# Second layer's attention: heads turned in pairs, with a projection between, and queries ahead of values

### Which function is being tuned?

```
q = w8a8_linear(x, wq, bq)                 # 8-bit quantized rows, scales applied after
k = cond @ wk.T + bk
v = cond @ wv.T + bv
scores = einsum("bhnd,bhld->bhnl", q, k) / sqrt(32) + mask
attn = softmax(scores)
o = einsum("bhnl,bhld->bhnd", attn, v)
out = w8a8_linear(o, wo, bo)               # added to x
```

### What was edited?

The lists of TensorE, of ScalarE and of the ring are put in another order. Within a group, two heads are turned, then a projection runs, then the other two heads are turned; ScalarE copies the first two, takes the exponentials, copies the projection, and then copies the other two. The second key projection of a group goes ahead of the outputs. In the third group the queries of the next sequence go ahead of its first values, and they are turned right after the output projection, ahead of the second values. The last group's heads stay in one piece. VectorE's and GpSimd's lists are as they were.

```diff
--- before.py
+++ after.py
@@ -1508,10 +1508,11 @@
         for b in range(B):
             n, more, before = b + 1, b + 1 < B, b > 0
             turned = lambda g: [("t", b, GH * g + j) for j in range(GH)]
-            order += turned(0) + [("k", n, 0)] * more + [("or", b - 1)] * before + [("k", n, 1)] * more
-            order += turned(1) + [("k", n, 2)] * more + [("x", n)] * more + [("oq", b - 1)] * before + [("k", n, 3)] * more
-            order += turned(2) + [("v", n, 0)] * more + [("q", n)] * more + [("o", b - 1)] * before + [("v", n, 1)] * more
-            order += [("qT", n)] * more + turned(3) + [("v", n, 2)] * more
+            first, second = lambda g: turned(g)[0:2], lambda g: turned(g)[2:4]
+            order += first(0) + [("k", n, 0)] * more + second(0) + [("or", b - 1)] * before + [("k", n, 1)] * more
+            order += first(1) + [("k", n, 2)] * more + second(1) + [("x", n)] * more + [("oq", b - 1)] * before + [("k", n, 3)] * more
+            order += first(2) + [("q", n), ("v", n, 0)] * more + second(2) + [("o", b - 1)] * before + [("qT", n), ("v", n, 1)] * more
+            order += first(3) + second(3) + [("v", n, 2)] * more
         order += [("or", B - 1), ("oq", B - 1), ("o", B - 1)]
         R = Ring(k, "a1_ring", [k.bank[4], k.bank[5], k.bank[7]], order)
 
@@ -1589,8 +1590,8 @@
                         nc.tensor.matmul(s_bank[j][0:S, 0:T], qT[b % 2][lane, g, :], kT[b % 2][lane, g, :], start=True, stop=True) \
                             .then_inc(scored, 1)
 
-                def turn_heads(b, g):
-                    for j in range(GH):
+                def turn_heads(b, g, heads):
+                    for j in heads:
                         h = GH * g + j
                         pe.wait_ge(exped, head(b, g, j) + 1)
                         pe.wait_ge(*R.free("t", b, h))
@@ -1649,40 +1650,45 @@
                 for b in range(B):
                     n, more, before = b + 1, b + 1 < B, b > 0
                     scores(b, 1)
-                    turn_heads(b, 0)
+                    turn_heads(b, 0, (0, 1))
                     if more:
                         keys(n, 0)
+                    turn_heads(b, 0, (2, 3))
                     if before:
                         turn_back(b - 1)
-                    outputs(b, 0)
                     if more:
                         keys(n, 1)
+                    outputs(b, 0)
 
                     scores(b, 2)
-                    turn_heads(b, 1)
+                    turn_heads(b, 1, (0, 1))
                     if more:
                         keys(n, 2)
+                    turn_heads(b, 1, (2, 3))
+                    if more:
                         turn_tokens(n)
                     if before:
                         turn_outputs(b - 1)
-                    outputs(b, 1)
                     if more:
                         keys(n, 3)
+                    outputs(b, 1)
 
                     scores(b, 3)
-                    turn_heads(b, 2)
+                    turn_heads(b, 2, (0, 1))
                     if more:
+                        queries(n)
                         values(n, 0)
-                        queries(n)
+                    turn_heads(b, 2, (2, 3))
                     if before:
                         project_out(b - 1)
+                    if more:
+                        turn_queries(n)
+                        values(n, 1)
                     outputs(b, 2)
+
                     if more:
-                        values(n, 1)
-                        turn_queries(n)
                         scores(n, 0)
-
-                    turn_heads(b, 3)
+                    turn_heads(b, 3, range(GH))
                     if more:
                         values(n, 2)
                     outputs(b, 3)
@@ -1910,8 +1916,8 @@
                         act.activation(p[g % 2][j][:], p[g % 2][j][:], ACT.Exp, bias=nm[:, b % 2, h:h + 1], scale=-1.0,
                                        accum_out=ls[:, b % 2, h:h + 1]).then_inc(exped, 1)
 
-                def copy_heads(b, g):
-                    for j in range(GH):
+                def copy_heads(b, g, heads):
+                    for j in heads:
                         h = GH * g + j
                         act.wait_ge(*R.full("t", b, h))
                         act.copy(pt[j][:].rearrange("p c s -> p (c s)"), R.bank("t", b, h)[:, 0:3 * S]) \
@@ -1938,26 +1944,32 @@
                 exponentials(0, 0)
                 for b in range(B):
                     n, more = b + 1, b + 1 < B
-                    copy_heads(b, 0)
+                    copy_heads(b, 0, (0, 1))
                     exponentials(b, 1)
                     if more:
                         copy_keys(n, 0)
+                    copy_heads(b, 0, (2, 3))
+                    if more:
                         copy_keys(n, 1)
 
-                    copy_heads(b, 1)
+                    copy_heads(b, 1, (0, 1))
                     exponentials(b, 2)
                     if more:
                         copy_keys(n, 2)
+                    copy_heads(b, 1, (2, 3))
+                    if more:
                         copy_keys(n, 3)
 
-                    copy_heads(b, 2)
+                    copy_heads(b, 2, (0, 1))
                     exponentials(b, 3)
                     if more:
                         copy_values(n, 0)
+                    copy_heads(b, 2, (2, 3))
+                    if more:
+                        copy_queries(n)
                         copy_values(n, 1)
-                        copy_queries(n)
-
-                    copy_heads(b, 3)
+
+                    copy_heads(b, 3, range(GH))
                     if more:
                         exponentials(n, 0)
                         copy_values(n, 2)
```

### Where does the old version spend its time?

One profiled execution on the slowest core, in us unless ns is written; L12 is line 12 of the kernel. 1 busy time (PEld: TensorE's weight loads), 2 busy tenths in 40 slices (PEclk: granted clock), 3 DMA queues, 4 the chain that ended last, 5 costly groups with the idle time before them and its releaser, 6 DMA issues. The chain is left out here.

```text
span 2493.3 us, 30147 instructions
## 1 busy us (share of the span) xinstructions
PE 2377.4 (95%) x10329; PEld 1284.9 (52%) x10329; DVE 1345.9 (54%) x3448; ACT 786.8 (32%) x2069; POOL 733.4 (29%) x728
## 2 busy tenths in 40 slices
PE   8999999989999998999979999989999899999899
PEld 4455455656356555555555565544444344444454
DVE  5544344126111324667667767676664355555797
ACT  1134344303011113555541010231110255655433
POOL 3655455204100004321133433320000165665200
PEclk9999999999999998999959999889999899999799
DMA  6026200014275533110043222450000321111100
GB/s 193 1 80 227 79 17 8 0 52 135 89 286 207 202 133 87 49 38 30 1 154 129 92 76 101 164 195 6 4 9 5 110 59 46 55 47 29 37 13 15
DMA packets 93678, 203.31 MB, mean 82 GB/s; under 512 B 18580, under 2 KB 37428, under 8 KB 91864
## 3 DMA queue, kind: packets, MB, share of 16 engines
q1 hardware_dynamic: 87384, 188.26, 22.4%
q0 software_dynamic: 6144, 13.13, 1.9%
HBM read 150.45 MB, written 45.94 MB: 79 GB/s over the span
## 5 line engine op out<-in xcount | busy, mean ns | idle before, releaser
L3645 POOL TENSOR_SCALAR a_p<-a_p,a_li 100x257 f32<-100x257 f32 x252 | 188.0, 766 | 110.7 <-DVE a_li L3508 110.7
L633 POOL TENSOR_SCALAR a_shared<-a_shared,a_li 128x361 f32<-128x361 f32 x104 | 131.5, 1265 | 182.7 <-DVE a_li L541 182.7
L3263 PE MATMUL bank<-l_early,a_ctx 128*128 128x512 f32 (+1 forms) x384 | 180.1, 614 | 0.0
L2560 PE MATMUL bank<-s_xT,s_w 128*128 128x400 f32 x512 | 179.2, 504 | 0.8 <-PEq L2757 0.8
L2560 PEld LDWEIGHTS bank<-s_xT,s_w 128*128 128x128 f32 x512 | 98.2, 192 | 77.2 <-issue 4.1
L1853 POOL DMA_INDIRECT a_got<-slots_y,slots_of x32 | 33.7, 1054 | 318.6 <-POOLq L1193 309.8
L3263 PEld LDWEIGHTS bank<-l_early,a_ctx 128*128 128x128 f32 (+1 forms) x384 | 68.8, 188 | 85.0 <-issue 85.0
L313 PE MATMUL bank<-a_wk,a_ctx 128*128 128x512 f32 (+1 forms) x192 | 95.0, 616 | 9.3 <-DMA a_wk<-in_L_xattn_Wk 5.6
L691 ACT ACTIVATE a_shared<-a_shared,a_nm 128x361 f32<-128x361 f32 x104 | 62.1, 597 | 98.9 <-DVE a_nm L535 98.9
L2570 PE MATMUL bank<-f_h,s_w 128*128 128x400 f32 x256 | 90.9, 499 | 0.0
L2629 ACT ACTIVATE f_sg<-bank 128x400 f32<-128x400 f32 x32 | 16.1, 503 | 236.6 <-PE bank L2560 236.6
(11 more groups left out here) (477 smaller groups left out, 4985.1 us busy)
## 6 DMA issues: line engine op xcount, KB each, us to landing
slots_x<-zero SPq DMA_DIRECT2D x4, 4096.0 KB, 27.0
f_triple<-in_L_ffn_triples SPq DMA_DIRECT2D x16, 768.0 KB, 4.3
rounded<-f_triple SPq DMA_DIRECT2D x16, 768.0 KB, 3.3
s_whole<-in_L_ffn_w SPq DMA_DIRECT2D x24, 512.0 KB, 3.9
e_wg<-in_L_ffn_w_gate SPq DMA_DIRECT2D x16, 704.0 KB, 4.5
e_wu<-in_L_ffn_w_up SPq DMA_DIRECT2D x16, 704.0 KB, 6.1
e_wd<-in_L_ffn_w_down SPq DMA_DIRECT2D x16, 512.0 KB, 4.4
e_xg<-slots_x SPq DMA_DIRECT2D x16, 512.0 KB, 5.4
```

What stands on the lines that cost most here:

```text
L633: pool.tensor_scalar(p[s % NP], p[s % NP], li[:, b % 2, h:h + 1], None, ALU.mult).then_inc(normed, 1)
L2560: mm = nc.tensor.matmul(banks[f % 2][:, 0:GT], w[:, kc, f * P:(f + 1) * P], xT[:, kc, :], start=(kc == 0), stop=(kc == KC - 1))
L3263: mm = nc.tensor.matmul(bank[0:m, :], columns[:, kc], w[:, kc, :], start=(kc == 0), stop=(kc == KC - 1))
L3645: pool.tensor_scalar(p[g % 2][j][:, lo:hi], p[g % 2][j][:, lo:hi], li[:, h, i:i + 1], None, ALU.mult) \
```

### How fast was the old version?

| what | value |
|---|---|
| median of three runs | 2490.7 us |
| span of the profiled execution | 2493.3 us |
| TensorE (PE) busy over the span | 2377.4 us, 95% |
| VectorE (DVE) busy | 1345.9 us, 54% |
| ScalarE (ACT) busy | 786.8 us, 32% |
| DMA, mean over the span | 82 GB/s |

### Did it help?

Change in run time: +0.91%.

The changed kernel takes 2513.64 us, the median of four runs (2507.62 to 2514.67), where the kernel before, run beside it, takes 2490.78 us. The ratio is 1.0091, with a 95% interval of 1.0070 to 1.0111: slower by 22.9 us. The profiled execution of the changed kernel is the shortest of the four, 2507.62 us; the others took 2513.11 to 2514.67.

A forecast was written before the change was run, and what follows sets the result against it. The prediction took TensorE to bound this stage, busy 35.13 of 36.30 us a sequence. Per sequence 2.3 + 0.9 - 0.92 = +2.3 us, for seven +16, so 2490.7 + 16 = 2507 us, range 2491 to 2518.

The forecast's parts named there:

- The wait for the turned queries: TensorE's wait before the next sequence's first scores, for ScalarE's copy: goes, 0.92 us each for seq. 1 to 7, 6.4 together.
- TensorE stands 2.3 us ahead of the turn-back: First group: the turn-back takes over k0's bank, which ScalarE copies out only after four exponentials; about 2.3 us per sequence.
- About 0.9 us ahead of the turn of the tokens in the second group: The turn of the tokens takes over k2's bank; it began at 1029.06, the copy of k2 ended at 1029.96.
- nothing in the third group: No wait counted there, because the value projection is longer than the exponentials.
- the 3.2 us that were forecast: Added waits per sequence at the ring's banks: 2.3 us at k0's and 0.9 us at k2's, none in the third group.
- TensorE's work is unchanged: In this stage TensorE's work, 35.13 of a sequence's 36.30 us, stays the same.
- the fourth head need no longer wait for its bank: The pairs of heads would remove this wait, perhaps giving back some tenths of a microsecond in each group.
- All seven sequences with projections lose alike: The net loss of one sequence, +2.3 us, was applied to seven sequences, giving +16 us.
- +16 us: Net loss over seven sequences, each 2.3 + 0.9 - 0.92 = +2.3 us; the next stage gives none of it back.

### Why the time rose as forecast, and what the forecast left out

The main cause: in the changed order TensorE turns back the outputs of the sequence before into the bank that the key projection k0 has just filled, while ScalarE copies k0 out only behind four exponentials that are not ready. TensorE stands 2.64 us for it in each of six sequences, and in some of them the projection behind the wait then runs at a slower clock. With ScalarE's copies put ahead of the exponentials in the first two groups, and TensorE's order left as changed, the wait fell to 0.21 us and the time to 2491.2 us, against 2513.6 us with the change and 2490.8 us before.

The forecast was 2507 us, slower than before, in a range of 2491 to 2518; 2513.6 us was measured. Point by point:

- *The wait for the turned queries, 0.92 us a sequence, goes.* It did. With the third group's reordering alone, which is what removes it, a middle sequence took 35.26 us in place of 36.30 and the kernel 2480.3 us.
- *TensorE stands 2.3 us ahead of the turn-back, at the bank of k0, because the exponentials come no earlier.* It stood 2.64 us. They came no earlier: the copy of k0 ended 13.36 us behind the sequence's first scores before the change and 13.39 us after it. VectorE sets them. Its quantization of the tokens has two steps of 2.00 and 1.37 us, which took 0.49 and 0.43 us once GpSimd's product was made to start behind them; the wait fell to 0.41 us and the time to 2495.9 us with every order as changed.
- *About 0.9 us ahead of the turn of the tokens in the second group, at the bank of the projection k2, and nothing in the third group.* It was 0.41 and 0.24 us. The sum of the three, 3.29 us, is near the 3.2 us that were forecast. The forecast read these waits off the distance between the same two pieces of work in the old trace and the end of the copy; that held to half a microsecond each.
- *TensorE's work is unchanged.* It was shorter, 34.59 us a sequence against 35.13. With the third group's reordering alone it was 34.84 us. That the fourth head need no longer wait for its bank fits this, and the forecast had it as a possible gain of some tenths a group, but no run separated it. So a sequence at full clock grew by 1.64 us, not by 2.3.
- *All seven sequences with projections lose alike.* This step failed: the first one became 1.26 us shorter. It has no turn-back, which is where the large wait sits.
- *The last sequence, and the clock, were left out.* This is the step that mis-sized the sum. The last sequence has no projections between its pairs, so with the second pair's copies behind the exponentials its outputs wait 2.46 and 2.16 us; it took 36.37 us against 30.97. With its copies alone put back it took 32.90 us; the remaining 1.9 us stand in rows at a granted clock of 0.52 of full speed. And in three of the six middle sequences of the profiled execution the key projection right behind the wait of 2.64 us took 3.60 to 4.29 us in place of 2.60. With the wait filled by matmuls that compute nothing of use, the turn-back came as late, all six projections took 2.60 us, and the kernel took 2505.5 us.

So +16 us were forecast from seven equal sequences, and the trace shows +9.8 from six, +5.4 from the last, +4.8 from the clock and -1.3 from the first: 18.8 us. The mechanism was right, but that the total came so near is in part luck: the seven sequences that were counted gave 8.6 us instead of 16, and the two terms that were left out gave 10.2.

The measured medians differ by 22.9 us, and the 4 us beyond the trace stay open. The profiled execution of the changed kernel took 2507.6 us, the three others 2513.1 to 2514.7. Their mean granted clock was 0.957, against 0.960 in the profiled one, so slower stretches of TensorE fit, but they have no trace that shows where. Behind this stage, where nothing was changed, the profiled executions of the kernels differ by up to 8.5 us as well.

One page bears on this. The Trainium skill, in "PSUM — Partial Sum Buffer", section "Engine vs sequencer instructions", says that ScalarE's queue is strictly first in, first out. The trace agrees: ScalarE stood idle for 2.12 us, and k0 was ready 0.15 us before the first exponential began, but ScalarE took it only behind the fourth, 2.49 us after it was ready.

### What carries over to other kernels?

When work is interleaved over a small ring of banks, list for each use the bank it takes over, who empties that bank, and what stands ahead of that copy in the reader's own list; a copy behind work that waits for a third engine holds up the writer. The old trace sized each wait here to within half a microsecond: take the distance between two pieces of work that stay the same, and compare it with the end of the copy. Then do the ends by themselves, since the first and last rounds lack the work that hides a wait, and add something for TensorE's clock where a wait of microseconds appears in a stream that had none so long; here that was 4.8 us of the stage.

### What did the runs show of the hardware?

A stand of 2.64 us in an otherwise unbroken stream was followed by a slower granted clock in 5 of 12 cases: the sequence's mean fell from 1.00 to 0.96, and the key projection behind the stand took 3.60 to 4.29 us in place of 2.60. The mean granted clock over such a turn-back and projection was 0.63 to 0.67 of full speed, so part of them ran at 1.2 and part at 2.4 GHz. Matmuls without use in the same place kept the clock at 1.00 in 6 of 6. The Trainium skill, in "TensorE: Matmul & The Clock Gate", section "What's actually happening", says that the gate follows how busy TensorE has been; the filled wait agrees.

Two steps of VectorE's quantization that read one tensor in SBUF and write one (100x512, float32) did not finish beside GpSimd's product and the addition after it, but ended behind them. The first, begun at 1131.78, ended at 1133.78, 0.29 us after the product's end at 1133.49, and took 0.49 us when the product came later. The second, begun at 1133.81, ended at 1135.18, 0.27 us after the addition's end at 1134.91. Not every step is held so: the row maximum of the same tensor, begun at 1130.67 inside the product, took 0.69 us, as it did where GpSimd ran nothing. The Trainium skill, in "SBUF — State Buffer", section "SBUF: two separate sides", describes the ports that VectorE and GpSimd share as an exclusive lock held for a whole instruction, not a split of bandwidth. The trace agrees for the two steps: of the first one's 2.00 us, 1.71 are the rest of GpSimd's product, and 0.29 follow it, where the step alone takes 0.49.
